# A two-layer graph network: six tiles of seven summed in PSUM by TensorE, and the last three tiles of the dense stage normalised by VectorE

## What was changed

TensorE adds the x product in tiles 0, 1, 2, 4, 5 and 6 of each group; VectorE adds it in tile 3 alone. In the last group ScalarE normalises tiles 0 to 3, and VectorE tiles 4 to 6. The sync engine stores the last group in two parts, one for each engine, and the readers of the table wait for 15 stores instead of 14.

```diff
-ADDED_BY_PE = (0, 2, 4, 6)
+ADDED_BY_PE = (0, 1, 2, 4, 5, 6)
+LAST_BY_ACT = 4
...
+        TABLE_STORES = NG7 + 1
...
-                sp.wait_ge(x1_ready, (g + 1) * T7)
-                sp.dma_start(rows_of(x1_table, g * T7, T7), x1[:, g * T7:(g + 1) * T7, :]).then_inc(table_out, 16)
+                m = T7 if g < NG7 - 1 else LAST_BY_ACT
+                sp.wait_ge(x1_ready, g * T7 + m)
+                sp.dma_start(rows_of(x1_table, g * T7, m), x1[:, g * T7:g * T7 + m, :]).then_inc(table_out, 16)
+            sp.wait_ge(rows_normed, T7 - LAST_BY_ACT)
+            sp.dma_start(rows_of(x1_table, NT - T7 + LAST_BY_ACT, T7 - LAST_BY_ACT), x1[:, NT - T7 + LAST_BY_ACT:NT, :]).then_inc(table_out, 16)
...
-            pool.wait_ge(table_out, 16 * NG7)
+            pool.wait_ge(table_out, 16 * TABLE_STORES)
...
+            dve.wait_ge(nb_ready, NG7)
+            for t in range(LAST_BY_ACT, T7):
+                n, h = NT - T7 + t, (NG7 - 1) % 2
+                V.tensor_scalar(row(n), row(n), rstd[:, h, t, 0:1], rstd[:, h, t, 1:2], ALU.mult, ALU.add).then_inc(rows_normed, 1)
...
-                for t in range(T7):
+                for t in range(T7 if g < NG7 - 1 else LAST_BY_ACT):
                     norm_row(g * T7 + t, g % 2, t).then_inc(x1_ready, 1)
```

More of the change, by code:

```diff
@@ L342, in program @@
         var_ready, rstd_ready, nb_ready, x1_ready = sem("var_ready"), sem("rstd_ready"), sem("nb_ready"), sem("x1_ready")
-        table_out = sem("table_out")
+        table_out, rows_normed = sem("table_out"), sem("rows_normed")
+        TABLE_STORES = NG7 + 1
         rows_in = [[sem(f"rows_in{h}{t}") for t in range(T7)] for h in range(2)]
@@ L1154, in attend_group @@
                 inverse_variance(h, m, var2_ready)
-            dve.wait_ge(table_out, 16 * NG7)
+            dve.wait_ge(table_out, 16 * TABLE_STORES)
             for g, (n0, n1) in enumerate(L1_GROUPS):
```

## The program it belongs to

```python
# L0: agg[k] = softmax over the edges of a node, of (Z U_k)[src]
w = softmax(head_w)
ssa = einsum('k,knr,kdr->nd', w, agg, U)
Z_half = 0.5 * Z + 0.5 * ssa
residual = Z_half - (Z_half @ Dmat.T) @ Dmat
grad_step = Z_half + 0.5 * (residual @ Dmat)
l0 = relu(grad_step - 0.05)
x = layernorm(x + l0)
# L1: xt = x @ weight; softmax over the heads of leaky_relu(alpha_l[row] + alpha_r[col])
x = layernorm(x + l1(x, src, dst))
```

## Where the time went without the edit

| | |
|---|---|
| median of 3 runs | 3786.35 us (3769.33 to 3789.15) |
| profiled execution | 3787.86 us, span 3786.0 us |
| TensorE busy | 1978.4 us (52%) |
| VectorE busy | 1921.4 us (51%) |
| ScalarE busy | 1170.4 us (31%) |
| GpSimd busy | 1722.8 us (46%) |
| dense stage | VectorE's first add at 3329.5 us, its last at 3428.2 us |
| first gather of the second layer | 3439.10 us |

### Profiler output for the unedited kernel

One profiled execution on the slowest core, in us unless ns is written; L12 is line 12 of the kernel. 1 busy time (PEld: TensorE's weight loads), 2 busy tenths in 40 slices (PEclk: granted clock), 3 DMA queues, 4 the chain that ended last, 5 costly groups with the idle time before them and its releaser, 6 DMA issues.

```text
span 3786.0 us, 61670 instructions
## 1 busy us (share of the span) xinstructions
PE 1978.4 (52%) x15249; PEld 1509.6 (40%) x15250; DVE 1921.4 (51%) x5861; ACT 1170.4 (31%) x3041; POOL 1722.8 (46%) x1833
## 2 busy tenths in 40 slices
PE   9343645454555445454445455354444544594785
PEld 8232423333434334343333334243333333453665
DVE  4353635454555545454444555455454544692656
ACT  1111323222233222323232332223232322353556
POOL 1544453444444454454444444544434444314662
PEclk7555555555555555555555555555555555596887
DMA  6211221121221112121212122121211221293342
GB/s 201 49 37 38 48 44 39 40 45 40 48 46 41 44 41 48 40 47 39 46 39 46 42 44 48 40 46 40 46 40 43 46 44 36 62 320 110 121 135 92
DMA packets 406592, 232.96 MB, mean 62 GB/s; under 512 B 284096, under 2 KB 371434, under 8 KB 406506
## 3 DMA queue, kind: packets, MB, share of 16 engines
q1 hardware_dynamic: 346666, 154.11, 14.9%
q0 software_dynamic: 59840, 77.87, 9.6%
HBM read 134.80 MB, written 42.55 MB: 47 GB/s over the span
## 4 chain that ended last, share of the span: by engine, by line
issue 18%; PE 17%; DVE 16%; another core or an unknown queue 15%; ACT 6%; ACTq 3%; SPq 2%; POOL 0%; DVEq 0%; DMA 0%; POOLq 0%
PE bank L1288 6%; PE bank L1305 4%; DVE xTb L878 4%; DVE arena L840 3%; ACT acc L1500 2%; DVE xto L979 2%; PE bank L1441 2%; DVE xto L984 1%; DVE arena L974 1%; ACTq L1500 1%; PE bank L1413 1%; SPq L418 1%; ACTq L1499 1%; ACT arena L1607 1%
## 5 line engine op out<-in xcount | busy, mean ns | idle before, releaser
L548 POOL DMA_INDIRECT arena<-z_table,sslot x1563 | 1487.5, 952 | 1728.2 <-SPq L399 1192.5
L1288 PE MATMUL bank<-arena 128*128 x4992 | 607.5, 229 | 567.0 <-issue 465.5
L1523 ACT ACTIVATE arena<-bank 128x272 f32<-128x272 f32 x416 | 268.0, 661 | 1604.4 <-remote 995.5
L1288 PEld LDWEIGHTS bank<-arena 128*128 128x128 bf16 x4992 | 467.8, 108 | 713.4 <-issue 622.4
L849 DVE TENSOR_TENSOR xin<-arena,bank 128x512 f32<-128x512 f32 x208 | 143.0, 688 | 1030.7 <-remote 696.0
L1500 ACT ACTIVATE acc<-xTb 128x68 f32 x1600 | 386.5, 312 | 377.2 <-issue 364.3
L1305 PE MATMUL bank<-xto,arena 128*128 128x68 bf16 x3328 | 331.7, 246 | 219.6 <-issue 219.5
L1305 PE MATMUL bank<-arena 128*128 128x68 bf16 x1664 | 300.3, 244 | 214.5 <-issue 140.0
L1305 PEld LDWEIGHTS bank<-xto,arena 128*128 128x128 bf16 x3328 | 284.5, 132 | 239.1 <-issue 238.9
L1276 PE MATMUL bank<-ident_b,arena 128*128 128x128 bf16 x1664 | 209.7, 305 | 307.2 <-remote 127.2
L840 DVE TENSOR_SCALAR arena<-iota_b,didx 128x128 bf16<-128x128 bf16 x1664 | 303.2, 265 | 34.9 <-issue 27.9
(11 more groups left out here) (250 smaller groups left out, 2528.8 us busy)
## 6 DMA issues: line engine op xcount, KB each, us to landing
arena<-arena SPq DMA_DIRECT2D x1660, 32.0 KB
arena<-z_table,sslot POOLq DMA_INDIRECT x1563
dspace<-in_xT SPq DMA_DIRECT2D x49, 256.0 KB
xmz_table<-agn SPq DMA_DIRECT2D x49, 256.0 KB
x_table<-arena SPq DMA_DIRECT2D x14, 896.0 KB, 4.6
arena<-in_x SPq DMA_DIRECT2D x13, 896.0 KB, 11.3
out<-arena SPq DMA_DIRECT2D x12, 896.0 KB
xin<-in_xT SPq DMA_DIRECT2D x8, 896.0 KB
```

What stands on the lines that cost most here:

```text
L548: pool.indirect_dma_start(ring[:, e % RING, :], None, z_table, bass.IndirectOffsetOnAxis(ap=sslot[:, e:e + 1], axis=0)).then_inc(tiles_in[ ...
L1288: last = T.matmul(zd_ps[g % 2][:, u * KR:(u + 1) * KR], onehotT[:, g * G + u, :], z3[:, bass.ds(tiles[u], 1), s, :].rearrange("p a c -> p ...
L1523: A.activation(sums[:, :, 1 + q * Q:1 + (q + 1) * Q].rearrange("p c j -> p j c"), sum_ps[q % 2][:, 0:Q * AW].rearrange("p (j c) -> p j c", ...
```

## A guess before measuring

The prediction took TensorE to set the pace of the dense stage. Its terms, 22.7 - 1.4 - 1.2, came to some 20 us more, and it forecast 3806 us for the kernel, with a range of 3788 to 3814.

## Timing with the edit

Change in run time: +0.4%.

| | before | changed |
|---|---|---|
| median, 42 runs each | 3775.12 us (3752.99 to 3801.8) | 3790.49 us (3770.95 to 3817.06) |
| ratio | | 1.004, 95% interval 1.0026 to 1.0054 |
| profiled span | 3786.0 us | 3801.5 us |
| TensorE busy | 1978.4 us | 1978.7 us |
| VectorE busy | 1921.4 us | 1912.9 us |

The changed kernel is slower by 0.4%: 15.1 us of 3775.12, with an interval of 9.8 to 20.4 us (3775.12 x 0.0026 and x 0.0054). The median of the kernel before over 42 runs lies 11.2 us under that of the three runs the forecast started from.

The account below looks back on a forecast made before the run.

Parts of the forecast that it names:

- What sets the pace: Dense stage: TensorE and VectorE (13.32 of 14 us busy) are both near their limit, and TensorE sets the pace.
- What an added tile costs: Dense stage, tiles 1 and 5: an identity matmul makes each cost 1.25 us instead of 0.44 us, 0.81 us more.
- the added matmuls of all 14 groups: Dense stage, TensorE's chain: 1.62 us more a group, 22.7 us over 14 groups.
- The strongest way to the other side: Dense stage: VectorE's pace causes the 0.2 us waits; group about 6.1 us, kernel about 3770 us; chance of faster 0.05.
- The end of the stage: End of the dense stage: 1.4 us less from a shorter VectorE lag, about 1.2 us from sharing the last rows.
- A shorter lag of VectorE: End of the dense stage: VectorE, one pass of about 0.35 us lighter per added tile, lags less, 1.4 us less.
- Sharing the last seven rows between ScalarE and VectorE: End of the dense stage: ScalarE's four rows take about 2.05 us, VectorE's three run beside them; about 1.2 us gained.
- The sum of 20 us for the stage: Dense stage: 22.7 - 1.4 - 1.2, some 20 us more, just over the half per cent (18.9 us).

## Afterwards

### Why the prediction was right in its mechanism, and where it missed

**What sets the pace: right, and this is the main cause.** It was said that TensorE, not VectorE, sets the pace of the dense stage, so that work moved from VectorE to TensorE lengthens it. The changed kernel's group of seven tiles takes 8.73 us against 7.08 us, TensorE is busy all the time, and VectorE, relieved from 13.32 to 10.01 us in a stretch of 14, waits 32.6 us for TensorE. With the added matmuls alone, and none of the rest of the change, the stage from the first product to the first gather took 132.3 us against 111.1 us.

**What an added tile costs: right.** It was put at 0.81 us: 0.43 us for the identity matmul and two changes of some 0.2 us between the 64-row product and the 128-row identity matmul. Measured, it is (8.73 - 7.08) / 2 = 0.82 us. The forecast put the added matmuls of all 14 groups at 22.7 us; from its first product to its last matmul TensorE took 98.03 us before and 120.77 us after, 22.74 us more. That this meets the forecast so closely is in part luck: 14 groups with 1.65 us each would be 23.1 us, but in the first group the transposes stand after tile 1 and part the pair of products already, so tile 1 adds only 0.51 us there (from the first product to that of tile 3, 4.02 us became 4.53). The runs show that the change of row count is what costs. With the product padded by zeros to 128 rows, and order, banks and waits kept, each step fell from 0.63 to 0.43 us and a group from 8.73 to 6.38 us. With two products ahead of two identity matmuls, four changes fewer in a group, it took 7.94 us. The Trainium skill, in TensorEngine Tiling (Array Packing), section Key Properties, states that a change of the tiling mode drains TensorE. If a change between 64 and 128 rows is such a change of mode, the traces agree, with 0.20 us for each; that the drain is what fills this time, no run here shows.

**The strongest way to the other side: did not happen.** It was that the 0.2 us were really waits for VectorE; a lighter VectorE would then have brought the group to about 6.1 us. The 0.2 us stayed when VectorE had 4 us of 14 to spare.

**The end of the stage: right.** A shorter lag of VectorE was put at 1.4 us, and went from 4.04 to 2.60 us. Sharing the last seven rows between ScalarE and VectorE was put at 1.2 us, and took the stretch from ScalarE's first row to the first gather from 7.93 to 6.68 us; with the split alone it was 6.67 us. The sum of 20 us for the stage was measured as 131.0 - 111.1 = 19.9 us, the same in both profiles of each kernel.

**What missed: the level that the sum was added to, and then the size of the rise in the whole kernel.** The forecast of 3806 us took the median of three runs, 3786.35 us, as the level of the kernel before. Over 42 runs it is 3775.12 us, and single runs go from 3752.99 to 3801.8 us, so a median of three that lies 11.2 us high is scatter, and the forecast's middle value took it over. These 11.2 us are most of the 15.5 us between 3806 and the measured 3790.49 us. The other 4.3 us lie in the rise: the forecast carried the stage's 20 us over to the kernel in full and called a slowdown of more than half a per cent the likeliest case, with 0.53 against 0.42 for less. Measured were 0.4%, 15.1 us with an interval of 9.8 to 20.4 us, by its middle value less than half a per cent. The sum lay 1 us over the bound, so on which side the time fell was nearly even by the forecast's own chances. The measured time lies in the range of 3788 to 3814 us, near its low end.

The scatter comes at least in part from outside the dense stage: two profiles of the same kernel reach that stage at 3328.0 and 3310.2 us. The second layer gives nothing back that could explain the smaller rise: it took 346.9 and 344.4 us before, and 344.3 and 347.3 us after.

**What stays open.** Whether the missing 5 us of the rise (15.1 us in the kernel, 19.9 us in the stage) are more than chance. Nothing shows that they are. In all five comparisons with the kernel before, the interval of the whole kernel's difference holds the difference of the dense stage:

| kernel | whole kernel, 95% interval, us | dense stage, us |
|---|---|---|
| changed | +9.8 to +20.4 | +19.9 |
| the split of the last group alone | -2.3 to +15.1 | -1.3 |
| two products before two identity matmuls | +6.0 to +32.1 | +9.3 |
| product padded to 128 rows | -19.2 to +8.3 | -9.6 |
| added matmuls alone | +19.7 to +39.3 | +21.2 |

### What to carry to other kernels

When two engines are both near their limit, find which one waits for the other before moving work: here VectorE was busy for 95% of the time and looked like the limit, but taking work from it did not shorten a group, as TensorE set the pace. Price a moved matmul from start to start in its new place, not by its own time: here 0.43 us of work cost 0.82 us, because it broke up a pair of like matmuls. Where matmuls of different row counts alternate, group the like ones or pad the smaller to the larger. Padding cut the group from 8.73 to 6.38 us, also below the 7.08 us of the kernel before, and a padded matmul took no longer. Before a forecast is set beside a bound, learn how far the kernel's own time scatters: here it was some 49 us from the lowest to the highest of 42 runs, for an effect of 20 us.

### What the runs showed of the hardware that was not expected

Where it follows a matmul of its own row count, a product of 64 rows takes 0.43 us for 256 float32 columns, and one padded to 128 rows takes the same; half the rows saved nothing, and mixed with full ones they cost 0.2 us at each change. The Trainium skill, in TensorE: Matmul & The Clock Gate, section Why this matters for your kernels, says that one matmul of 32 rows takes as long as one of 128; the traces show the same for 64 rows.

The step into the transposes, whose weights are 128 rows by 64 columns, was 0.43 us after a 128 by 128 matmul in the kernel with the padded product, the same as between two equal ones:

```profile
3387.71 0.59 PE L1431 MATMUL bank<-xTb,ident 128*128 128x256 f32 x2
3388.14 0.93 PE L1405 MATMUL bank<-ident,acc 128*64 128x128 f32 x7
```

So the gap of 0.2 us was seen where the row count changed, and not where only the columns of the weights did.

Two profiles of one program ended the edge stage at 3310.2 and at 3328.0 us, a difference nearly as large as the 19.9 us studied here, while the dense stage repeated within 0.1 us. A change in such a stage is measured there, in a profile, far more sharply than by the time of the kernel.
